# Expert blocks in pairs, a contraction split 128 + 48 in quarters of TensorE, and down weights fetched by DMA

### Which function is being tuned?

```python
# xf: (2048, 256), wg and wu: (14, 176, 256), wd: (14, 256, 176)
g = silu(einsum('td,efd->etf', xf, wg))
u = einsum('td,efd->etf', xf, wu)
o = einsum('etf,edf->etd', g * u, wd)
y = einsum('etd,te->td', o, combine)     # combine: two weights per token
z = silu(xf @ sg.T) * (xf @ su.T) @ sd.T  # the shared expert
x = x + gb * (y + z)
```

### Which lines change?

The loop works on two blocks at a time: on TensorE two `turn_rows`, two `turn_product`, two `expand`, two `contract`, and then the rests of both. The contraction over 176 is a part of 128 rows and a rest of 48. The rest of an even block lies in rows 0 to 47 and that of an odd block in rows 64 to 111, so that the four rests of two blocks (two grains each) are in four quarters of TensorE. Each block's product is turned in two pieces and copied out of PSUM by two VectorE instructions instead of one. The second grain's down weights are copied by a DMA on SyncE instead of by VectorE, into one of four tiles, and a second DMA brings the first grain's rest to the rows that it needs; SyncE reads both experts' numbers for each block. The rests of all experts are loaded twice from memory (rows 0 and 64). GpSimd issues its gathers two blocks further ahead.

```diff
-HALF = INTER // 2
-HPAD = 96
+REST = INTER - P
...
-        wd = sb2("wd", [HPAD, 2, EXPERTS, HID])
+        wd = sb2("wd", [P, 2, EXPERTS, HID])
...
+        def rest_rows(u):
+            return slice(ROWS_OF * u, ROWS_OF * u + REST)
...
-            for s in range(2):
-                sp.dma_start(wd[0:HALF, s], wd_d[:, s * HALF:(s + 1) * HALF, :].rearrange("e p n -> p e n")).then_inc(ffn_w_in, 16)
+            sp.dma_start(wd[:, 0], wd_d[:, 0:P, :].rearrange("e p n -> p e n")).then_inc(ffn_w_in, 16)
+            for u in range(2):
+                sp.dma_start(wd[rest_rows(u), 1], wd_d[:, P:INTER, :].rearrange("e p n -> p e n")).then_inc(ffn_w_in, 16)
+            def expert_at(g):
+                return sp.value_load(eid[0:1, g:g + 1], min_val=0, max_val=EXPERTS - 1)
...
+            for n in range(BLOCKS):
+                u = n % 2
+                second, first = expert_at(SHARES * n + 1), expert_at(SHARES * n)
+                sp.wait_ge(psOut, HEAD + n - 3)
+                sp.dma_start(second_wd[:, n % 4], wd[:, :, ds(second, 1), :].rearrange("p k o n -> p k (o n)")).then_inc(second_wd_done[n % 4], 16)
+                sp.dma_start(first_rest[rest_rows(u), n // 2 % 2, :], wd[rest_rows(u), 1, ds(first, 1), :].rearrange("p o n -> p (o n)")
+                             ).then_inc(first_rest_done[n % 4], 16)
...
             def turn_product(n, u):
                 pe.wait_ge(hg_done, HEAD + n + 1)
                 pe.wait_ge(hgT_done, HEAD + n - 1)
-                for s in range(2):
-                    mm = pe.transpose(PROD[u][0:HPAD, s * P:(s + 1) * P], hg[u][:, s, :], ident[:])
-                mm.then_inc(psProd, 1)
+                pe.transpose(PROD[u][:, 0:P], hg[u][:, 0:P], ident[:])
+                pe.transpose(PROD[u][0:rest_rows(u).stop, P:2 * P], hg[u][:, P - ROWS_OF * u:INTER], ident[:]).then_inc(psProd, 1)
 
             def contract(n, u, e):
                 pe.wait_ge(hgT_done, HEAD + n + 1)
                 pe.wait_ge(ob_done, HEAD + n - 1)
-                pe.wait_ge(second_wd_done, n + 1)
-                for k in range(2):
-                    pe.matmul(OUT[u][FIRST_HALF, 0:HID], hgT[u][:, k, FIRST_HALF],
-                              wd[:, k, ds(e, 1), :].rearrange("p o n -> p (o n)"), start=(k == 0), stop=(k == 1))
-                    mm = pe.matmul(OUT[u][SECOND_HALF, 0:HID], hgT[u][:, k, SECOND_HALF], second_wd[0:HPAD, u, k, :],
-                                   start=(k == 0), stop=(k == 1))
-                mm.then_inc(psOut, 1)
+                pe.wait_ge(second_wd_done[n % 4], 16 * (n // 4 + 1))
+                pe.matmul(OUT[u][FIRST_HALF, 0:HID], hgT[u][:, 0, FIRST_HALF],
+                          wd[:, 0, ds(e, 1), :].rearrange("p o n -> p (o n)"), start=True, stop=False)
+                pe.matmul(OUT[u][SECOND_HALF, 0:HID], hgT[u][:, 0, SECOND_HALF], second_wd[:, n % 4, 0, :], start=True, stop=False)
+
+            def contract_rest(n, u):
+                rows = rest_rows(u)
+                pe.wait_ge(first_rest_done[n % 4], 16 * (n // 4 + 1))
+                pe.matmul(OUT[u][FIRST_HALF, 0:HID], hgT[u][rows, 1, FIRST_HALF], first_rest[rows, n // 2 % 2, :], start=False, stop=True)
+                pe.matmul(OUT[u][SECOND_HALF, 0:HID], hgT[u][rows, 1, SECOND_HALF], second_wd[rows, n % 4, 1, :],
+                          start=False, stop=True).then_inc(psOut, 1)
...
+            for a in range(0, BLOCKS, 2):
+                next_at_work = [expert(n) for n in two_of(a + 2)]
+                for n in two_of(a + 4):
+                    turn_rows(n)
+                for n in two_of(a):
+                    turn_product(n, n % 2)
+                for n, e in zip(two_of(a + 2), next_at_work):
+                    expand(n, n % 2, e)
+                for n, e in zip(two_of(a), at_work):
+                    contract(n, n % 2, e)
+                for n in two_of(a):
+                    contract_rest(n, n % 2)
                 at_work = next_at_work
...
+            for a in range(0, BLOCKS, 2):          # ScalarE
+                experts = [second_expert(n) for n in two_of(a + 2)]
+                for n in two_of(a):
+                    keep_gate(n, n % 2)
+                    if n + 2 < BLOCKS:
+                        keep_rows(n + 2, n % 2)
+                for n, e in zip(two_of(a + 2), experts):
+                    copy_second_gu(n, e)
...
+            def keep_product(n, u):                # VectorE
                 dve.wait_ge(psProd, HEAD + n + 1)
                 dve.wait_ge(psOut, HEAD + n - 1)
-                dve.tensor_copy(hgT[u][:], PROD[u][0:HPAD, 0:2 * P]).then_inc(hgT_done, 1)
-                if left >= 1:
-                    copy_second_wd(n + 1, e)
+                dve.tensor_copy(hgT[u][:, 0, :], PROD[u][:, 0:P])
+                dve.tensor_copy(hgT[u][rest_rows(u), 1, :], PROD[u][rest_rows(u), P:2 * P]).then_inc(hgT_done, 1)
...
+            for a in range(0, BLOCKS, 2):
+                for n in two_of(a):
+                    keep_product(n, n % 2)
...
+                for n in two_of(a + 2):
+                    product(n, n % 2)
+                for n in two_of(a):
+                    keep_out(n, n % 2)
...
-            pool.memset(wd[64:HPAD], 0.0).then_inc(wd_pads_done, 1)
+            pool.memset(wd[:, 1], 0.0).then_inc(wd_pads_done, 1)
...
+            for n in range(GATHERS, GATHERS + 2):
+                pool.wait_ge(psRows, n - GATHERS + 1)
+                gather(n)
             for n in range(BLOCKS):
                 pool.wait_ge(ob_done, HEAD + n + 1)
                 pool.indirect_dma_start(chosen, bass.IndirectOffsetOnAxis(ap=dest[:, n:n + 1], axis=0), ob[n % 4][:], None
                                         ).then_inc(ob_out[n % 4], 16)
-                if n + GATHERS < BLOCKS:
-                    gather(n + GATHERS)
+                if n + GATHERS + 2 < BLOCKS:
+                    pool.wait_ge(psRows, n + 3)
+                    gather(n + GATHERS + 2)
```

More of the change, by code:

```diff
@@ L83, in adaln_block @@
             with nc.sbuf_tensor("second_wgu", [P, 2, KC, 2 * INTER], F32) as second_wgu:
-                with nc.sbuf_tensor("second_wd", [P, 2, 2, HID], F32) as second_wd:
-                    pass
+                with nc.sbuf_tensor("second_wd", [P, 4, 2, HID], F32) as second_wd:
+                    with nc.sbuf_tensor("first_rest", [P, 2, HID], F32) as first_rest:
+                        pass
         mod3 = sb("mod3", [P, BATCH, 3, HID])
@@ L163, in adaln_block @@
         bsil = [sb2(f"bsil{i}", [P, INTER]) for i in range(2)]
-        hg = [sb2(f"hg{i}", [P, 2, HPAD]) for i in range(2)]
-        hgT = [sb2(f"hgT{i}", [HPAD, 2, P]) for i in range(2)]
+        hg = [sb2(f"hg{i}", [P, INTER]) for i in range(2)]
+        hgT = [sb2(f"hgT{i}", [P, 2, P]) for i in range(2)]
         ob = [sb2(f"ob{i}", [P, HID]) for i in range(4)]
@@ L270, in adaln_block @@
         psRows, hbT_done, psGU, bsil_done = flag("psRows"), flag("hbT_done"), flag("psGU"), flag("bsil_done")
-        second_gu_done, second_wd_done = flag("second_gu_done"), flag("second_wd_done")
+        second_gu_done = flag("second_gu_done")
+        second_wd_done, first_rest_done = ([flag(f"{w}_done{u}") for u in range(4)] for w in ("second_wd", "first_rest"))
         hg_done, psProd, hgT_done, psOut, ob_done = flag("hg_done"), flag("psProd"), flag("hgT_done"), flag("psOut"), flag("ob_done")
-        pads_done, wd_pads_done = flag("pads_done"), flag("wd_pads_done")
+        wd_pads_done = flag("wd_pads_done")
         picked_in = [flag(f"picked_in{q}") for q in range(len(PICKS))]
@@ L335, in gate_times_up, with two_of @@
                               ).then_inc(sg_mul, 1)
[L337 to L341, removed]
+        def two_of(a):
+            return tuple(n for n in (a, a + 1) if n < BLOCKS)
+        def rest_rows(u):
+            return slice(ROWS_OF * u, ROWS_OF * u + REST)
         @block.sync
@@ L454, in _ @@
             sp.wait_ge(wd_pads_done, 1)
-            for s in range(2):
-                sp.dma_start(wd[0:HALF, s], wd_d[:, s * HALF:(s + 1) * HALF, :].rearrange("e p n -> p e n")).then_inc(ffn_w_in, 16)
+            sp.dma_start(wd[:, 0], wd_d[:, 0:P, :].rearrange("e p n -> p e n")).then_inc(ffn_w_in, 16)
[3 more added lines that the diff above has]
+                return sp.value_load(eid[0:1, g:g + 1], min_val=0, max_val=EXPERTS - 1)
+            sp.wait_ge(ffn_w_in, 80)
+            sp.wait_ge(slots_known, 1)
+            sp.wait_ge(ps_table, 1)
+            for n in range(BLOCKS):
[5 more added lines that the diff above has]
+                             ).then_inc(first_rest_done[n % 4], 16)
             for r in range(4):
@@ L896, in _ @@
             down(2)
-            pe.wait_ge(ffn_w_in, 64)
-            pe.wait_ge(pads_done, 2)
+            pe.wait_ge(ffn_w_in, 80)
             pe.wait_ge(slots_known, 1)
             pe.wait_ge(rows_known, 2)
-            at_work = expert(0)
-            expand(0, 0, at_work)
```

(51 more changed lines are left out.)

### Where does the old version spend its time?

One profiled execution on the slowest core, in us unless ns is written; L12 is line 12 of the kernel. 1 busy time (PEld: TensorE's weight loads), 2 busy tenths in 40 slices (PEclk: granted clock), 3 DMA queues, 4 the chain that ended last, 5 costly groups with the idle time before them and its releaser, 6 DMA issues.

```text
span 431.0 us, 8136 instructions
## 1 busy us (share of the span) xinstructions
PE 402.0 (93%) x2725; PEld 255.3 (59%) x2725; DVE 271.9 (63%) x601; ACT 197.5 (46%) x405; POOL 173.4 (40%) x189
## 2 busy tenths in 40 slices
PE   7989888899999999999899999999999999999875
PEld 7757555576666655567554476654555555555564
DVE  6884777887868686625426659814566666655345
ACT  3424556474757565723422622145665655654100
POOL 4332142072826162620004482152777766763200
PEclk9999999999999989985979999789999999999999
DMA  8765635243525241054005917320323333331395
GB/s 291 223 148 127 121 86 151 81 122 79 141 59 135 66 122 54 4 166 146 2 0 183 335 30 147 72 87 14 104 94 99 99 93 93 99 88 49 113 332 178
DMA packets 37326, 49.89 MB, mean 116 GB/s; under 512 B 4807, under 2 KB 32743, under 8 KB 37031
## 3 DMA queue, kind: packets, MB, share of 16 engines
q1 hardware_dynamic: 30388, 36.25, 30.6%
q0 software_dynamic: 3744, 10.23, 7.7%
q10 hardware_dynamic: 3154, 2.90, 2.1%
HBM read 27.19 MB, written 9.34 MB: 85 GB/s over the span
## 4 chain that ended last, share of the span: by engine, by line
PE 80%; DVE 10%; issue 3%; DMA 3%; SPq 2%; POOL 1%; ACT 1%; DVEq 0%; POOLq 0%; ACTq 0%
PE bank L869 12%; PE bank L792 9%; PE bank L887 7%; PE bank L494 7%; PE bank L592 6%; PE bank L554 6%; DVE mx L1217 4%; PE bank L807 4%; PE bank L620 4%; PE bank L855 3%; PE bank L519 3%; PE bank L578 3%; PE bank L925 2%; PE bank L643 2%; PE bank L879 2%
## 5 line engine op out<-in xcount | busy, mean ns | idle before, releaser
L977 ACT ACTIVATE probs<-bank 128x512 f32<-128x512 f32 x128 | 72.7, 597 | 64.8 <-PE bank L578 64.6
L1217 DVE TENSOR_REDUCE mx<-bank 128x2 f32<-128x512 f32 x112 | 74.2, 684 | 32.2 <-PE bank L554 32.0
L554 PE MATMUL bank<-kst,qst 48*128 48x256 f32 x224 | 48.3, 322 | 9.5 <-DVE mx L1217 8.8
L869 PE MATMUL bank<-wgu,hbT 128*64 x156 | 54.5, 472 | 0.0
L871 PE MATMUL bank<-second_wgu,hbT 128*64 128x352 f32 x156 | 54.5, 472 | 0.0
L1703 POOL DMA_INDIRECT chosen<-ob,dest x39 | 38.6, 990 | 38.1 <-DVE ob L1558 33.8
L578 PE MATMUL bank<-qst,kst 50*128 50x256 f32 x256 | 52.5, 330 | 0.7 <-DMA qst<-mrow 0.7
L554 PEld LDWEIGHTS bank<-kst,qst 48*128 48x128 f32 x224 | 31.6, 187 | 32.7 <-DVE mx L1217 19.0
L1695 POOL DMA_INDIRECT gathered<-h_rows,tok x39 | 37.9, 972 | 22.6 <-issue 11.6
L887 PE MATMUL bank<-wd,hgT 96*64 x156 | 40.1, 379 | 0.6 <-DVE hgT L1546 0.6
L889 PE MATMUL bank<-second_wd,hgT 96*64 96x256 f32 x156 | 40.1, 379 | 0.0
(11 more groups left out here) (205 smaller groups left out, 792.2 us busy)
## 6 DMA issues: line engine op xcount, KB each, us to landing
wgu<-in_wgu SPq DMA_DIRECT2D x2, 2464.0 KB
qst<-qk_hi SPq DMA_DIRECT2D x28, 128.0 KB, 3.0
kst<-qk_hi SPq DMA_DIRECT2D x28, 128.0 KB, 3.5
mod<-mod_scr SPq DMA_DIRECT2D x8, 384.0 KB, 3.7
wgu<-chosen SPq DMA_DIRECT2D x6, 512.0 KB, 8.7
wd<-in_wd SPq DMA_DIRECT2D x2, 1232.0 KB
h_rows<-h SPq DMA_DIRECT2D x8, 256.0 KB, 5.4
out<-x ACTq DMA_DIRECT2D x8, 256.0 KB, 2.3
```

The costliest lines, as they stand in the source:

```text
L554: mm = pe.matmul(SM[e][:, qt * SEQ:(qt + 1) * SEQ], qst[b % STACKS][rows, pair, qt * P:qt * P + P], kst[b % STACKS][rows, pair, :], start= ...
L869: pe.matmul(GU[u][FIRST_HALF, 0:2 * INTER], hbT[u][:, k, FIRST_HALF], wgu[:, k, ds(e, 1), :].rearrange("p o n -> p (o n)"), start=(k == 0) ...
L977: act.activation(probs[:, (g % 2) * 4 + j], ST[h % 2][:], ACT.Exp).then_inc(exp_done, 1)
L1217: dve.tensor_reduce(mx[b % 2][:, :, at], SM[e][:].rearrange("p (t k) -> p t k", t=TPB), AX.X, ALU.max).then_inc(max_done, 1)
```

### What were the times without the change?

| | |
|---|---|
| time, median of 3 runs | 429.95 us (427.85 to 431.39) |
| profiled execution: its time, its span | 432.88 us, 431.0 us |
| busy over the span | PE 93%, DVE 63%, ACT 46%, POOL 40% |
| stretch 320 to 350 us (inside the loop over blocks), 30 us | PE 30.00, DVE 18.77, ACT 17.93, POOL 21.10 us busy; granted clock 1.00; DMA share 0.31, 95 GB/s |
| queue q1 (issued by SyncE and ScalarE), whole span | 30388 packets, 36.25 MB, 30.6% of 16 engines' time |
| `second_wd` copy on VectorE (line 1531) | 39 times, 421 ns each |
| clearing the pad of `wd` on GpSimd (line 1685) | 32 x 7168, 6.06 us |

### What did the forecast say?

TensorE was taken to bound the 39-block loop at 2.79 us per block; quarters save 0.22 us and pairs perhaps 0.1, but GpSimd stops the fall at about 2.57 for about 29 blocks. Forecast 421.5 us, range 415 to 431.

### Did it help?

Run time went up by 3.2%.

The changed kernel took 446.44 us (median of 4 runs, 439.73 to 447.57) against 430.07 us before: slower, ratio 1.032 (95% interval 1.018 to 1.046). Measured a second time it took 441.73 us (6 runs, 436.47 to 447.10) against 428.34 us, ratio 1.031 (1.023 to 1.039). The ratios leave out executions more than 1.5% above the fastest of the same kernel, so they are not the ratios of the medians, and both profiles of the changed kernel were taken in such slow executions.

The account below looks back on a forecast made before the run.

Parts of the forecast that it names:

- TensorE's work per block shrinks by 0.22 us through quarters: Contraction in the loop: three steps' time per block instead of four, saving 0.22 us, 39 x 0.22 = 8.6 us.
- by perhaps 0.1 us through pairs: TensorE in the loop: working in pairs halves changes between kinds of work, worth perhaps another 0.1 us per block.
- GpSimd then holds the loop at about 2.57 us per block: Loop, about 29 blocks with gathers: gather and scatter, 0.97 + 0.99 us and 0.3 us ahead of each, set the floor.
- The rival: Loop: weight-copy packets or SyncE's two register reads and two issues take 3.2 us per block, ending at 446 us; slower 0.15.
- The rival's other reason: Loop's DMA engines: 304 packets of 1 KB per block at 69 ns, 1.3 us beside 0.9 us of gathers and scatters.
- VectorE's extra copy stays off the path: VectorE in the loop: loses 0.42 us of copying per block, gains about 0.1, and stays off the path.

Follow-up runs that it names:

- the two other kernels with quarters and a lighter SyncE: Against the changed kernel: expert numbers read once ahead of the loop, 423.74 us; 256 KB of second-grain weights copied by VectorE instead of SyncE's DMA, 424.31 us.

### Why was the prediction wrong?

The forecast was 421.5 us, faster; the kernel came out at 446.44 us, slower than before by 3% (ratio 1.032). The main cause: SyncE, which had nothing to do in this loop before, became its slowest engine. Per block it reads two expert numbers into registers (with small steps behind each) and issues two transfers, one after another, in 3.09 us, where a block had taken 2.79 us and where TensorE after the change needs 2.50 us. With the two reads done once ahead of the loop and everything else kept, transfers and bytes too (all blocks then copy the weights of block 0's experts), the kernel took 423.74 us, 18.0 us less than the 441.73 us that the changed kernel took when it was measured again; its loop was 100.8 us against 118.8 and 120.7 us in the changed kernel's two profiles, so the loop holds that whole difference. With both reads done twice the kernel took 483.57 us.

- **That TensorE's work per block shrinks by 0.22 us through quarters, and by perhaps 0.1 us through pairs.** Right in kind. Once SyncE is out of the way, two blocks take 5.00 us instead of 5.58: 0.29 us per block, a little under the sum of 0.32 us. The quarters were priced too high: with the rests in column halves two blocks take 5.27 us, so pairs give about 0.15 us per block and quarters about 0.13. The prediction gave a step in quarters the 0.22 us of a step in halves and nothing to the passage into them; the step took 0.26 us, and the first one came 0.32 us after the last step on 128 rows.
- **That GpSimd then holds the loop at about 2.57 us per block.** Right in size for a kernel in which SyncE is not in the way: with the 48 KB copy moved to VectorE the chain runs through GpSimd at 2.56 to 2.58 us per block in the middle of the loop. It is not a strict floor: with the numbers read once the chain there passes through TensorE at 2.50 us per block, while GpSimd, at 2.58, falls behind a little. That the kernel with the 48 KB on VectorE took 421.42 us, nearly the 421.5 us forecast, is partly luck; the two other kernels with quarters and a lighter SyncE took 423.74 and 424.31 us.
- **That a block after the change takes the longest of TensorE's, GpSimd's and VectorE's work, 2.57 us, with SyncE's part only in a rival.** This is the step that failed. The sum put SyncE at nothing, although the change gives it two register reads and two issues per block; they took 3.09 us and set the period. The rival, with its 446 us and a chance of 15% for all slower endings, named two possible reasons, and one of them was true, but its 3.2 us for SyncE was assumed and not added up. The trace of before could have given part of it: a read of an expert's number takes 0.28 to 0.30 us there on the other queues, and an issue of a 128 KB transfer in attention 2.52 / 4 = 0.63 us. Those alone give 2 x 0.3 + 2 x 0.63 = 1.86 us, still under 2.57. The other 1.2 us were to be seen only afterwards: small steps, about 0.29 us behind each read and 0.14 us around each issue, and a first read that is longer behind the two issues (0.71 us in the block shown, 0.56 us in the median of 33 blocks).
- **The rival's other reason, that the 304 KB of copied weights per block are too much for the DMA engines.** Not what happened. The engines ran at a share of 0.63 in the changed kernel's loop and at 0.73 in the faster loop with the numbers read once. The 13,802 further packets of the queue of SyncE and ScalarE took (0.379 x 445.8 - 0.306 x 431.0) x 16 = 593 us of engine time, 43 ns each, where 69 ns had been assumed.
- **That VectorE's extra copy stays off the path.** Right: two copies of 283 ns in place of one of 421 ns, and with 48 KB of copying put on it besides, the kernel had the lowest median of the set.
- **Not settled.** Of the 13.4 us by which the changed kernel is slower when measured again, the loop holds 8.8 to 10.7 us. Ahead of the loop the profiles of kernels with nearly the same instructions there lie from 285.8 to 297.3 us, with the changed kernel's two the longest, and no run told the rest apart from that spread.

The Trainium skill's page "DMA: Bandwidth & Descriptors", section "Latency and other measured facts", gives about 600 ns as the floor of such a read (a tensor_load), without saying from which memory. Here the numbers lie on chip, the median on SyncE with one read per block is 0.27 us and the longest read in the changed kernel's loop 0.87 us, so the measurement decides: the floor is lower here, and a read behind two issues can be longer. An estimate by the page's figure gives 1.2 us for the two reads of a block; in the block shown they took 0.71 + 0.26 = 0.97 us, and 1.56 us with their steps.

The Trainium skill's page "Trainium Kernel Development and Optimization", section "Key Constraints", says that issuing transfers from several engines "only saves the sequencer's issue time". The trace agrees that the issuing time is a cost of its own: transfers landed in 2.8 us in the median with the DMA engines at a share of 0.63, while the issuing queue was full. No run here issued the two transfers from two engines.

### What carries over to other kernels?

Work moved to an engine that looks idle is not free: sum that engine's own instructions per turn of the loop, register reads, small steps and DMA issues included, since a busy table doesn't count them, and compare the sum with the loop's period. If every counted engine has slack after a change, look for a queue in the chain of waits. Taking a suspect's instructions out while the bytes stay, and then doubling them, tells an issue-bound loop from a transfer-bound one in two runs.

### What did the runs show of the hardware?

- In the changed kernel's loop (33 blocks) a register read on SyncE took 0.26 to 0.49 us behind another read, in the median 0.27 us, and 0.28 to 0.87 us as the first read behind two DMA issues, in the median 0.56 us. Where a block had one issue the median was 0.27 us. About 0.29 us of small steps lie behind each read; issues took 0.65 us (256 KB) and 0.58 us (48 KB) in the median.
- Four float32 matmuls of 48 rows by 64 columns in the four quarters began within 0.02 us of each other and repeated after 0.26 us, where two in column halves repeat after 0.21 to 0.22 us. The first four began 0.32 us after the last step in halves.
- TensorE's granted clock was 0.94 from 320 to 380 us of the changed kernel, where the engine was busy 26.4 to 26.6 of each 30 us, and 1.00 from 320 to 350 us with the numbers read once, busy 29.9 of 30. The two do not always go together: in the changed kernel's second profile it was 1.00 from 320 to 350 us with the engine busy 25.65 us. That profile's loop was no shorter (120.7 against 118.8 us), which speaks against the lower clock having cost the first one much.
